# Weighing in place in the operator's tail, gates on semaphores of their own, triangle weights requested in the norm's block

**Profiler page.** One profiled execution on the slowest core, in us unless ns is written; L12 is line 12 of the kernel. 1 busy time (PEld: TensorE's weight loads), 2 busy tenths in 40 slices (PEclk: granted clock), 3 DMA queues, 4 the chain that ended last, 5 costly groups with the idle time before them and its releaser, 6 DMA issues. The chain is left out here.

```text
span 2279.6 us, 53126 instructions
## 1 busy us (share of the span) xinstructions
PE 1870.3 (82%) x16246; PEld 1397.2 (61%) x16246; DVE 1607.1 (70%) x4215; ACT 1487.1 (65%) x3680; POOL 539.6 (24%) x801
## 2 busy tenths in 40 slices
PE   3999817879987999999969988714888985889898
PEld 2666517778875999999746666511366632346643
DVE  5777677889976888888544678874686487457346
ACT  2777503288879888888755577733765653666676
POOL 1555314000000000000331223241265421136321
PEclk9999959889999999999979999956999998899999
DMA  4000010030000000000000012132221143222067
GB/s 168 1 0 0 0 57 0 1 148 0 0 1 0 2 0 0 0 0 0 1 1 2 2 30 30 29 47 73 99 78 70 57 145 99 106 79 89 22 202 240
DMA packets 56114, 107.14 MB, mean 47 GB/s; under 512 B 9936, under 2 KB 13008, under 8 KB 54352
## 3 DMA queue, kind: packets, MB, share of 16 engines
q1 hardware_dynamic: 46800, 96.34, 11.8%
q0 software_dynamic: 4608, 8.39, 2.6%
q10 hardware_dynamic: 4608, 1.16, 0.3%
HBM read 55.53 MB, written 50.33 MB: 46 GB/s over the span
## 5 line engine op out<-in xcount | busy, mean ns | idle before, releaser
L1348 PE MATMUL bank<-l_pt,X 128*128 128x128 f32 x2176 | 265.6, 275 | 0.0
L1282 DVE SCALAR_TENSOR_TENSOR X<-X 128x256 f32<-128x256 f32 x544 | 227.2, 479 | 46.1 <-ACT X L1311 45.8
L1348 PEld LDWEIGHTS bank<-l_pt,X 128*128 128x128 f32 x2176 | 254.2, 192 | 0.0
L1311 ACT ACTIVATE X<-X 128x256 f32 (+1 forms) x544 | 232.1, 501 | 3.3 <-PEq L1163 3.3
L1390 POOL TENSOR_TENSOR Y<-Y,X 128x512 f32 x32 | 40.0, 1268 | 764.7 <-ACT X L1425 764.7
L1089 PE MATMUL bank<-X,l_q 128*128 128x128 f32 x1280 | 156.5, 278 | 9.6 <-DVE l_q L1043 9.6
L1089 PEld LDWEIGHTS bank<-X,l_q 128*128 128x128 f32 x1280 | 150.3, 194 | 10.8 <-DVE l_q L1043 9.9
L2254 PE MATMUL bank<-l_ws_parts,l_pj_high 64*128 64x256 f32 x1024 | 126.6, 307 | 30.4 <-POOL l_pj_low L2239 13.3
L1337 PE MATMUL bank<-c_eye,X 128*128 128x128 f32 x1088 | 143.1, 275 | 5.6 <-DVE X L1282 5.6
L1043 DVE SCALAR_TENSOR_TENSOR l_q<-X,l_q 128x256 f32<-128x256 f32 x320 | 132.2, 479 | 4.4 <-ACT l_q L1118 3.9
L1118 ACT ACTIVATE l_q<-X 128x256 f32<-128x256 f32 x320 | 133.6, 493 | 0.0
(11 more groups left out here) (332 smaller groups left out, 4836.1 us busy)
## 6 DMA issues: line engine op xcount, KB each, us to landing
chunks_kept<-l_nz_x SPq DMA_DIRECT2D x64, 256.0 KB, 2.0
gates_kept<-l_pj_g SPq DMA_DIRECT2D x64, 256.0 KB, 2.0
l_ot_x<-chunks_kept SPq DMA_DIRECT2D x64, 256.0 KB, 3.3
l_ot_g<-gates_kept SPq DMA_DIRECT2D x64, 256.0 KB, 3.9
X<-in_x SPq DMA_DIRECT2D x4, 2048.0 KB, 14.4
x_kept<-Y SPq DMA_DIRECT2D x8, 1024.0 KB, 10.6
l_pt<-x_kept POOLq DMA_DIRECT2D x32, 256.0 KB, 4.3
out_x<-l_ot_o SPq DMA_DIRECT2D x32, 256.0 KB, 2.1
```

The lines of the kernel that those rows point to most:

```text
L1282: last = dve.scalar_tensor_tensor(out=values[:, g % 2, n, :], in0=t.xs_flat[:, ds(2 * p + 1, 1), :].rearrange("p a n -> p (a n)"), scalar= ...
L1311: ins = act.activation(values[:, g % 2, n, :], t.xs_flat[:, ds(2 * p, 1), :].rearrange("p a n -> p (a n)"), ACT.Identity, scale=t.v[:, ds( ...
L1348: mm = pe.matmul(m.ps[4 + 2 * par + b][:, 0:N], v_sb[:, g % 2, b, n * P:(n + 1) * P], t.pt[:, b, 4 * g + n, :], start=(g == 0 and n == 0), ...
```

**Timings so far.**

- time, median of 3: 2283.93 us (2283.51 to 2285.76)
- the profiled execution, its time: 2281.47 us
- its span: 2279.6 us
- TensorE busy: 1870.3 us, 82%
- VectorE busy: 1607.1 us, 70%
- ScalarE busy: 1487.1 us, 65%
- GpSimd busy: 539.6 us, 24%
- mean granted TensorE clock: 0.933

**Computes.**

```python
# second layer (Fourier operator), its end
m = _fno_layer(an, m0cw, m0sw, H, W, inner_norm=True, act=True)
m = _fno_layer(m, m1cw, m1sw, H, W, inner_norm=True, act=False)
out = _inorm(m, mon_w, mon_b) + a            # and then x1 + out
# third layer
out = jnp.einsum('bkjd,bkid->bijd', left, right) / n
out = layer_norm(out, on_a, on_b) * out_gate
return out @ Wo + bo
# fourth layer
t = jnp.einsum('bikh,bjkh->bijh', a, b)
t = _layernorm(t, lnh_g, lnh_b)
out = (t @ Wo.T + bo) * g_o
# the whole
x = x + _L0_conv_ref(_gn(x), ...)
x = x + _L1_conv_ref(_gn(x), ...)
x = x + _L2_conv_ref(_gn(x), ...)
x = x + _L3_conv_ref(_gn(x), ...)
```

**Patch.** In the tail ScalarE weighs the chunk in X itself, with no wait for a buffer, in groups of four a slot, and x1 is added there one slot later. The triangle layers' weights have tiles and semaphores of their own, and are requested in the block of the group norm ahead. In the output phase the gate has its own semaphores: it is requested when its buffer has been read, x as before when the chunk is finished.

```diff
-def group_norm_columns(nc, m, parts):
+def group_norm_columns(nc, m, parts, following=None):
     with nc.Block() as block:
+        @block.sync
+        def _(sp):
+            if following:
+                for label, tile in m.pair_weights.items():
+                    sp.dma_start(tile[:, :], m.dram[f"l{following}_{label}"]).then_inc(m.sem_weights[following - 2], 16)
+
...
 def weighed_in(slot):
-    if slot < 34:
+    if slot < 33:
         return (slot - 13,) if slot >= 13 else ()
-    return {34: (21, 22), 35: (23, 24, 25, 26), 36: (27, 28, 29, 30), 37: (31,)}[slot]
+    return tuple(range(4 * slot - 112, 4 * slot - 108)) if slot < 36 else ()
+
+def loaded_in(slot):
+    if slot < 33:
+        return weighed_in(slot)
+    return weighed_in(slot - 1) if slot > 33 else ()
...
                 act.wait_ge(s.coef, event_for(2, c))
-                if c >= 4:
-                    act.wait_ge(s.f_done, c - 3)
                 for r in range(ROWS):
                     at = c * ROWS + r
-                    ins = act.activation(w[:, c % 4, r * N:(r + 1) * N], m.X[:, at * N:(at + 1) * N], ACT.Identity,
+                    ins = act.activation(m.X[:, at * N:(at + 1) * N], m.X[:, at * N:(at + 1) * N], ACT.Identity,
                                          scale=al[:, at:at + 1], bias=bt[:, at:at + 1])
...
                 pool.wait_ge(s.f_w, c + 1)
-                pool.dma_start(w[:, c % 4], m.x1[:, c * CH:(c + 1) * CH], accum_op=ALU.add).then_inc(m.sem_added[c % 4], 16)
+                if c >= 4:
+                    pool.wait_ge(m.sem_added[c % 4], 16 * (c // 4))
+                pool.dma_start(chunk(m.X, c), m.x1[:, c * CH:(c + 1) * CH], accum_op=ALU.add).then_inc(m.sem_added[c % 4], 16)
...
-                for c in weighed_in(slot):
+                for c in loaded_in(slot):
                     residual(c)
...
-                                                   scalar=t.a1[:, at:at + 1], in1=w[:, c % 4, r * N:(r + 1) * N],
+                                                   scalar=t.a1[:, at:at + 1], in1=m.X[:, at * N:(at + 1) * N],
...
-            @block.sync
-            def _(sp):
-                for tile, label in ((w, "w"), (wb, "b"), (wg, "wg"), (wo, "wo"), (bg, "bg"), (bo, "bo"), (norm, "norm")):
-                    sp.dma_start(tile[:, :], m.dram[f"{name}_{label}"]).then_inc(s.weights, 16)
-                sp.wait_ge(s.weights, 112)
-
             @block.vector
             def _(dve):
-                dve.wait_ge(s.weights, 112)
+                dve.wait_ge(loaded, 112)
...
-                    def load(c, four):
-                        for source, target in ((m.kept, x_in), (m.gates, g_in)):
-                            sp.dma_start(target[:, four], source[ds(c, 1), :, :].rearrange("a p n -> p (a n)")) \
-                              .then_inc(s.ot_in[four], 16)
+                    def load_sum(c, four):
+                        sp.dma_start(x_in[:, four], m.kept[ds(c, 1), :, :].rearrange("a p n -> p (a n)")).then_inc(s.ot_in[four], 16)
+
+                    def load_gate(c, four):
+                        sp.dma_start(g_in[:, four], m.gates[ds(c, 1), :, :].rearrange("a p n -> p (a n)")).then_inc(s.ot_gate[four], 16)
+
+                    def gates(c, even):
+                        for par in range(2):
+                            if first:
+                                sp.wait_ge(s.ot_y, c + par + 3)
+                            else:
+                                sp.wait_ge(s.ot_done, c + par + 5)
+                            load_gate(c + 4 + par, 2 * even + par)
...
+                    def pair(c, even):
+                        if first:
+                            gates(c, even)
+                            for par in range(2):
+                                store(c - 2 + par, 2 * (1 - even) + par)
+                                load_sum(c + 2 + par, 2 * (1 - even) + par)
+                        else:
+                            gates(c - 2, 1 - even)
+                            for par in range(2):
+                                store(c - 2 + par, 2 * (1 - even) + par)
+                                load_sum(c + 2 + par, 2 * (1 - even) + par)
...
                     for four in range(4):
-                        load(four, four)
-                    with sp.Fori(0, NCH // 4 - 1) as c4:
-                        for four in range(4):
-                            store(4 * c4 + four, four)
-                            load(4 * c4 + 4 + four, four)
+                        load_gate(four, four)
+                        load_sum(four, four)
+                    if first:
+                        gates(0, 0)
+                    with sp.Fori(0, NCH // 4 - 2) as c4:
+                        for even in (1, 0):
+                            pair(4 * c4 + (2 if even else 4), even)
+                    pair(NCH - 6, 1)
...
-                            dve.wait_ge(s.ot_in[2 * even + par], 32 * c4 + 32)
+                            dve.wait_ge(s.ot_gate[2 * even + par], 16 * c4 + 16)
...
-        group_norm_columns(nc, m, NCH)
+        shapes = {"w": 4 * C, "b": 4 * C, "wg": P, "wo": P, "bg": 1, "bo": 1, "norm": 4}
+        m.pair_weights = {label: sb("pair_" + label, [P, n]) for label, n in shapes.items()}
+        m.sem_weights = [ctx.enter_context(nc.semaphore(f"sem_weights{k}")) for k in range(2)]
+        group_norm_columns(nc, m, NCH, following=2)
         layer(nc, m, triangle, 2)
-        group_norm_columns(nc, m, NCH)
+        group_norm_columns(nc, m, NCH, following=3)
         layer(nc, m, triangle, 3, last=True)
```

More of the change, by code:

```diff
@@ L1524, in transforms @@
     late = t.late
-    z_sb, pre, w = late.take(2, CH), late.take(2, CH), late.take(4, CH)
+    z_sb, pre = late.take(2, CH), late.take(2, CH)
     a3, p1, be, p2, rw, rq, al, bt = (late.take(N) for _ in range(8))
@@ L2009, in triangle @@
         s = parallel_sems(
-            m, "weights nz_mean nz_square nz_var nz_log nz_rs nz_done "
+            m, "nz_mean nz_square nz_var nz_log nz_rs nz_done "
                "pj_high pj_begun pj_lowered pj_low pj_raw pj_graw pj_sig pj_gate pj_mul "
@@ L2013, in triangle @@
                "ot_stage ot_turned ot_sb ot_mean ot_square ot_var ot_log ot_rs ot_step ot_y ot_out ot_done ot_sum",
-"gates nz_stage tt_stage", "kept ot_in" + ("" if first else " sent"), name + "_")
-        w, wb, ws = sb("w", [P, 4 * C]), sb("wb", [P, 4 * C]), sb("ws", [P, 4 * C])
-        wg, wgs, wo, wos = (sb(n, [P, P]) for n in ("wg", "wgs", "wo", "wos"))
+"gates nz_stage tt_stage", "kept ot_in ot_gate" + ("" if first else " sent"), name + "_")
+        w, wb, wg, wo, bg, bo, norm = m.pair_weights.values()
+        loaded = m.sem_weights[layer - 2]
+        ws, wgs, wos = sb("ws", [P, 4 * C]), sb("wgs", [P, P]), sb("wos", [P, P])
         ws_parts, wgs_parts = sb("ws_parts", [P, 2, 4 * C], F32R), sb("wgs_parts", [P, 2, P], F32R)
-        bg, bo, norm = sb("bg", [P, 1]), sb("bo", [P, 1]), sb("norm", [P, 4])
         centre, shift = sb("centre", [P, P]), sb("shift", [P, 4])
@@ L2053, in _ @@
             def _(pe):
-                pe.wait_ge(s.weights, 112)
+                pe.wait_ge(loaded, 112)
                 pe.wait_ge(step.sem, spread_done)
@@ L2402, in _ @@
                     for four in range(4):
-                        load(four, four)
-                    with sp.Fori(0, NCH // 4 - 1) as c4:
-                        for four in range(4):
-                            store(4 * c4 + four, four)
-                            load(4 * c4 + 4 + four, four)
+                        load_gate(four, four)
[6 more added lines that the diff above has]
+                    pair(NCH - 6, 1)
+                    if first:
+                        for par in range(2):
+                            store(NCH - 6 + par, par)
+                            load_sum(NCH - 2 + par, 2 + par)
+                    else:
+                        pair(NCH - 4, 0)
                     if not first:
@@ L2517, in take @@
                             dve.wait_ge(s.ot_out, i + 1)
-                            dve.wait_ge(s.ot_in[2 * even + par], 32 * c4 + 32)
                             if first:
+                                dve.wait_ge(s.ot_in[2 * even + par], 16 * c4 + 16)
                                 dve.scalar_tensor_tensor(out=rows(y, i), in0=split(bank), scalar=out_bias,
@@ L2526, in take, with finish @@
                                                          in1=g_in[:, 2 * even + par], op0=ALU.add, op1=ALU.mult).then_inc(s.ot_done, 1)
-                    def finish(c, even):
+                    def finish(c, c4, even):
                         for par in range(2):
@@ L2535, in finish @@
                             else:
+                                dve.wait_ge(s.ot_in[four], 16 * c4 + 16)
                                 dve.tensor_tensor(o_st[:, four], o_st[:, four], x_in[:, four], ALU.add).then_inc(s.ot_sum, 1)
@@ L2542, in pair @@
                         normed(4 * c4 + 2 * even, c4, even)
```

(4 more changed lines are left out.)

**Predicted.** It took gate waits to bound the first triangle layer's output loop, late weight requests the layer starts, and its own chain the tail. Gains 12.5 + 7.5 + 3 = 23 us: 2283.9 - 23 = 2261 us, range 2254 to 2269.

**After the run.** The edit saved 0.78% of the run time.

The changed kernel takes 2266.14 us (median of 4 runs, 2260.86 to 2267.91); the kernel before took 2283.72 us beside it (4 runs, 2281.13 to 2285.76). The ratio is 0.9922, with a 95% interval of 0.9908 to 0.9936: 17.8 us faster. The profiled execution took 2264.59 us, its span is 2262.8 us, the mean granted TensorE clock 0.934 (before 0.933).

What follows compares the result with a forecast made beforehand.

Steps and rivals of the forecast that it cites:

- What bound the loop before: First triangle layer's output loop: VectorE's wait for a late-requested gate, 15.2 us in 14 waits, keeps the pair at 7.6 us.
- Why the gate was late: First triangle layer's output loop: gate requested only after the chunk four earlier finished; asking over a pair earlier removes the wait.
- The next bound: First triangle layer's output loop: VectorE's own 6.5 us a pair, counted as 6.65; gain 14 x 0.9 = 12.5 us.
- The weights: Both triangle layers: weights requested beside the norm land about 3.7 us sooner, twice; with a little spare 7.5 us.
- The tail: Second layer's tail: additions of 20 to 23 leave earlier, chunk 24 follows at 1531.5, end at 1546.1; 3 us counted.
- The last layer's loop: Last layer's output loop: TensorE works 79.25 of 80 us, no gate is waited for; the change gives nothing.
- The other side: Tail averages about 5 us late, TensorE holds output loop at 7.6 us, loads gain little: 2289 us; chance of slower 0.02.

**Why the prediction was right, and where its steps missed.**

**The whole.** Forecast were 2261 us and a gain of 23 us; measured were 2266.14 us and 17.8 us (ratio 0.9922, 0.9908 to 0.9936). The main cause is the output loop of the first triangle layer: there VectorE stood still 15.2 us for gates that had not landed, and the loop went from 121.23 to 111.24 us. The new gate loads alone, with tail and weights as before, took 2273.74 us, 9.8 us less than before; the early weights alone took 2274.63 us, 8.0 us less. Their sum is the whole gain, within some 4 us. The time lies inside the forecast range although the loop was put 2.5 us too high and the tail 3 us: both misses point the same way, and the range had 8 us of room on that side.

**What bound the loop before.** That VectorE's wait for the gate, and no engine's work, set the pair's 7.6 us was right: the wait is gone, and the pair takes 6.89 us.

**Why the gate was late.** The forecast took the late request for the cause, and the request over a pair earlier for the cure. As an account of what the change does this holds: the gates now land some 10 us ahead of their use. As the cause of the wait it was too narrow: the loop lacked only 1.1 us a pair, and that much can be had without asking earlier. With the gate requested at the old time but ahead of x, on a semaphore of its own, the kernel took 2271.89 us (ratio 0.9956), no slower than with the early request (0.9957). At that old time the semaphore alone gave 2284.0 us (ratio 1.0006), the place alone 2283.73 us (1.0005): nothing. On a shared semaphore the gate product also waits for x, which it doesn't need; behind x the gate is issued 0.44 us later and has one more transfer of 256 KB in front of it. Taking both away left 1.6 of the 15.2 us of waits. So the cause of the wait is that the gate of a request at that time was held up by x in both ways, and the early request, which the change adds, isn't needed to end it, as long as the hand-over between TensorE and VectorE holds the pair at 6.89 us. The early request wasn't tried on the shared semaphore, so it stays open whether it needs the gate's own; in the changed kernel's trace x also lands ahead of the gate product, by at least 0.76 us, which speaks against that.

With three transfers in front the second gate of a pair landed 4.16 us after its issue in the mean, with two in front 3.88 us when it had its own semaphore, and 3.54 us when it shared one. The Trainium skill, "DMA: Bandwidth & Descriptors", section "Queues, rings and completion order", says that on each DMA engine descriptors are consumed in ring order, while a later one may finish its write before an earlier one. The traces agree in so far as the gate with one transfer fewer in front landed sooner, by 0.3 and 0.6 us in the mean; single pairs scatter by as much (3.83 to 4.60 us before).

**The next bound.** The forecast put VectorE's own 6.5 us a pair next, and with 6.65 us a pair a gain of 12.5 us; the loop gained 10.0. (Its sum, 14 x 0.9, is 12.6, and from 7.6 to 6.65 us a pair it would be 14 x 0.95 = 13.3, further off.) The term was mis-sized because two engines with 6.59 us of work each don't make a pair of 6.6 us when they take turns. TensorE's output product goes to VectorE, which needs 1.10 us for the sum into Y, and TensorE wants that bank back after a single centring of 1.10 us; hand-over included it stands still 0.3 us a pair, and then VectorE does for as long. With the output product of a pair's second chunk moved ahead of half the transposes, and nothing else, the changed kernel took 2257.55 us (ratio 0.9883), and the loop 104.74 us, 6.47 us a pair, so the two engines weren't full at 6.89.

**The weights.** Forecast 3.7 us twice, 7.5 us; the traces have 3.8 and 3.9 us. The loads now leave with the norm's first instruction, and what is left is a wait of 2.9 us in both layers together. The last of the seven, 2 KB, is issued at 1557.07 us and used 1.89 us later. The Trainium skill, "DMA: Bandwidth & Descriptors", section "Anatomy of one DMA — SWDGE (gpsimd) path", puts the fixed part of a transfer that GpSimd issues at about 2.0 us. This load is issued by SyncE, and its 1.89 us are close to that figure.

**The tail.** Forecast 3 us, measured close to nothing. The profile of the kernel before has 50.35 us from the sum of chunk 19 to the last moments, the changed one 49.17; but the six kernels with the old tail have 50.35, 50.01, 49.82, 48.99, 48.73 and 48.58 us, and the two with the new tail as it is 49.17 and 49.60: the means are 49.41 and 49.39. So the term of 3 us was mis-sized. I had seen that the additions of 20 to 23 start later and put no number on it, and took 1531.5 for the sum of chunk 24 where no row gave that time; it came at 1533.45. VectorE reads the averages of the last group behind the sum of chunk 20, and that sum now waits until 1519.63 for its addition, so the averages are read at 1521.41 and not at 1516.59, the last four-chunk burst of additions leaves 2.4 us later (1529.13 against 1526.70), and the steadier pace after it only wins that back. With the averages read ahead of that sum, and nothing else moved, the same stretch of the changed kernel took 45.49 us, and the kernel 2258.36 us (ratio 0.9899).

**The last layer's loop.** Forecast: nothing, because TensorE is full there. It took 105.11 us before and 104.96 after.

**The other side.** The strongest way to a slower kernel was that the tail's averages come 5 us late and TensorE holds the loop at 7.6 us. The first half happened, at 4.8 us, and cost what the tail would have gained; the second happened at 0.3 us a pair, not at 1.1.

**What to carry to other kernels.**

Look at what a wait counts before you move a request: a semaphore shared by two transfers makes the reader of the first wait for the second, and the trace names only the one that came last. Without asking earlier, the cure took both a semaphore for each reader and the first needed first in the queue. Asking over a pair earlier on top of that added no time that could be measured, but it turned 0.1 us of slack into 10, so look at the slack and not only at the time before you call one of two cures needless. After a wait is gone, look for the next bound in the order in which two engines hand a buffer to and fro, since two busy sums that nearly fill the period say little on whether they overlap. And a step with small data and a long chain behind it, such as reading averages, should not stand in an engine's order behind work that waits for a transfer.

**What the runs showed that I had not expected.**

- One place in the queue, with the gate on its own semaphore, took VectorE's wait from 1.09 to 0.11 us a pair, and only 0.44 us of that are the issue and 0.25 us the transfer no longer in front; the rest is the next bound, which brings VectorE later to the gate product.
- The gate product of the changed kernel has 10 us of slack, and a kernel with 0.1 us of slack is as fast.
- The gate's own semaphore alone gave a ratio of 1.0006 and its place ahead of x alone 1.0005; together they gave 0.9956.
- TensorE and VectorE can both be at work all of the time in this loop (54.90 and 54.95 of 54.95 us); both are then busy for longer than the 52.7 of 55.11 us that they showed while they took turns.
- Six kernels whose code is the same up to the tail's sum of chunk 19 reached it between 1496.3 and 1501.0 us: 4.7 us that no change explains, more than a small term of such a sum. The three of them that were profiled on one chip lie within 0.5 us (1496.3 to 1496.8).
